# One core: mixture-of-experts slots cut 128, 128 and 80 instead of three times 112, expert 7's first product cut in two, and the first merge put ahead of the last expert outputs

**Trace summary.** How to read it: one execution, slowest core, us unless ns; L and a number is a source line. 1 busy time by engine, 2 the same in 40 slices (tenths; PEclk the granted TensorE clock), 3 DMA queues, 4 the chain that set the end, 5 groups by cost and what they waited for, 6 DMA issues and landing times.

```text
span 1314.0 us, 17857 instructions
## 1 busy us (share of the span) xinstructions
PE 1226.6 (93%) x7234; PEld 643.3 (49%) x7234; DVE 694.6 (53%) x1283; ACT 409.4 (31%) x509; POOL 152.8 (12%) x230
## 2 busy tenths in 40 slices
PE   4999999998399999997899999999999999999994
PEld 1444444454266666664444455555544444444441
DVE  8988885787355555555664333222244434345343
ACT  4333333544254444442555122231221111111110
POOL 2110110133100000001631000000000112112100
PEclk9899999999599999999899999999999999999996
DMA  9600004044877777755642112231123200001001
GB/s 370 244 17 30 33 17 142 33 193 177 295 241 236 237 236 241 240 184 176 218 167 96 65 49 80 65 111 51 48 83 109 97 1 32 32 33 65 33 16 45
DMA packets 53081, 158.89 MB, mean 121 GB/s; under 512 B 6107, under 2 KB 6363, under 8 KB 52993
## 3 DMA queue, kind: packets, MB, share of 16 engines
q1 hardware_dynamic: 35616, 94.04, 20.0%
q0 software_dynamic: 9024, 33.56, 7.3%
q10 hardware_dynamic: 8352, 30.09, 7.1%
HBM read 109.55 MB, written 48.11 MB: 120 GB/s over the span
## 4 chain that ended last, share of the span: by engine, by line
PE 70%; DMA 2%; DVE 1%; ACT 1%; issue 0%; POOL 0%; POOLq 0%; DVEq 0%; SPq 0%
PE ps_e L1215 9%; PE ps_e L1200 9%; PE ps_t L1639 8%; PE ps_t L1664 8%; PE ps_t L1682 8%; PE ps_t L1712 8%; PE ps_t L1674 7%; PE ps_t L1731 7%; PE ps_t L1751 3%; PE ps_e L1185 2%; PE ps_t L1760 1%; PE ps_t L1626 1%; DMA xs<-BIG,place_i 1%; DMA BIG<-results,slot_i 1%; PE ps_t L1721 0%
## 5 line engine op out<-in xcount | busy, mean ns | idle before, releaser
L1215 PE MATMUL ps_e<-BIG 128*112 128x512 f16 x576 | 128.0, 379 | 0.0
L1245 DVE SCALAR_TENSOR_TENSOR BIG<-BIG 128x1024 f16<-128x1024 f32 x68 | 82.3, 1224 | 66.2 <-ACT BIG L1099 65.8
L530 PE MATMUL ps_l<-BIG 128*128 128x512 f16 x480 | 115.6, 393 | 1.1 <-DVE BIG L680 1.1
L1200 PE MATMUL ps_e<-BIG 128*128 128x336 f16 x768 | 113.0, 310 | 1.1 <-ACT BIG L1103 1.0
L1639 PE MATMUL ps_t<-BIG 128*128 128x512 f16 x480 | 107.8, 386 | 1.2 <-issue 1.2
L1712 PE MATMUL ps_t<-BIG,X 128*128 128x512 f16 x480 | 105.2, 379 | 0.0
L1664 PE MATMUL ps_t<-BIG 128*128 128x512 f16 (+1 forms) x576 | 105.1, 344 | 0.0
L1682 PE MATMUL ps_t<-BIG,X 128*128 128x512 f16 x480 | 103.9, 379 | 0.0
L1215 PEld LDWEIGHTS ps_e<-BIG 128*112 128x112 f16 x576 | 73.2, 130 | 45.8
L1200 PEld LDWEIGHTS ps_e<-BIG 128*128 128x128 f16 x768 | 75.4, 99 | 38.9 <-issue 2.5
L572 PE MATMUL ps_l<-BIG 128*128 128x512 f16 x400 | 88.4, 379 | 1.1 <-DVE BIG L816 1.1
(11 more groups left out here) (225 smaller groups left out, 1575.9 us busy)
## 6 DMA issues: line engine op xcount, KB each, us to landing
BIG<-w SPq DMA_DIRECT2D x60, 512.0 KB, 4.2
xs<-BIG SPq DMA_DIRECT2D x3, 3584.0 KB, 31.9
results<-BIG ACTq DMA_DIRECT2D x24, 448.0 KB, 4.1
g_row<-xs ACTq DMA_DIRECT2D x21, 448.0 KB, 4.2
X<-x SPq DMA_DIRECT2D x18, 512.0 KB, 7.3
stage_t<-s SPq DMA_DIRECT2D x32, 256.0 KB, 3.3
rows<-BIG SPq DMA_DIRECT2D x10, 512.0 KB, 2.6
xres<-X ACTq DMA_DIRECT2D x10, 512.0 KB, 5.6
```

The costliest lines, as they stand in the source:

```text
L530: mm = pe.matmul(h_ps[:, h, :], xT[:, j % 2, a, k, :], w[:, k, b, h * HALF:(h + 1) * HALF], start=bool(first and (j or i % 3 == 0)), stop= ...
L1200: mm = pe.matmul(h_ps[m % 2], w1s[:, k, b, f * P:(f + 1) * P], xT[:, e % 2, a, k, :], start=(k == 0 and a + b == 0), stop=(k == KD - 1 and ...
L1215: mm = pe.matmul(y_ps(m)[:, h * HALF:(h + 1) * HALF], hT[:, a, k, i * UNIT:(i + 1) * UNIT], w2s[:, k, b, h * HALF:(h + 1) * HALF], start=( ...
L1245: dve.scalar_tensor_tensor(lo_, src, WS, hi_, ALU.mult, ALU.subtract).then_inc(w_lo, 1)
```

**Timings so far.**

- time, median of 3 runs: 1312.68 us (1311.14 to 1313.59)
- profiled execution, its own time: 1315.7 us
- its span: 1314.0 us
- TensorE busy: 1226.6 us, 93% of the span
- VectorE busy: 694.6 us, 53%
- ScalarE busy: 409.4 us, 31%
- GpSimd busy: 152.8 us, 12%
- mean granted TensorE clock: 0.964 of full

**Computes.**

```python
# layer 0, mixture of experts, on the normalized rows
probs = softmax(einsum('bsd,ed->bse', x, gate_w)); topk_probs, topk_idx = top_k(probs, 2)
h = gelu(einsum('bsd,fed,bske->bskf', x, w1, oh) + take(b1, topk_idx))   # 1024 -> 512
y = einsum('bskf,def,bske->bskd', h, w2, oh) + take(b2, topk_idx)         # 512 -> 1024
out = sum(y * topk_probs[..., None], axis=-2)
# layer 1, two graph layers; deg = number of incoming edges
agg = segment_sum(h[edge_src], edge_dst); mean = agg / max(deg, 1)
h @ W_self + mean @ W_neigh + b          # relu after the first
# whole: x += gnn0(norm(x)); x += moe(norm(x)); x += gnn1(norm(x)); x += ffn1(norm(x))
```

**Change tried.** Slot tiles have 128, 128 and 80 rows in place of three times 112. For expert 0 each slot tile is transposed into PSUM banks of its own, with no wait for the one before to be copied out. The weight loads 4 to 7 of expert 0 are issued behind its slot rows and no longer beside the scatters, and ScalarE and VectorE take the splits of expert 0's second weights and of expert 1's weights later. Expert 7's first product is made for 128 columns, then the outputs of its first slot tile, then the first product for the other 208 columns, then the other two output tiles. The fetches and the merge of node tile 0 come ahead of VectorE's last two `leave`, and the fetches of node tile 1 behind the first normalization; the degree row is copied out behind the first normalization, and the second transposes stand behind both halves of `first(0)`. From the second block of features on, the self and neighbour products stop at column 1250 and leave out the 30 padding columns. The corresponding changes of `rows_in`, `put`, `hidden` and `leave` (rows and columns by slot tile) and of the loop for further passes are left out below.

```diff
@@ -46,10 +46,11 @@
...
-UNIT = 112
-GROUP = 3 * UNIT
+UNITS = [(0, 128), (128, 128), (256, 80)]
+GROUP = 336
...
+REAL = [(0, 512), (512, 512), (1024, NODES - 1024)]
...
@@ -977,13 +978,17 @@
...
-                h_ps = [ps[:, b, 0:GROUP] for b in range(2)]
-                x_ps = [ps[:, 2 + a, :].bitcast(F16)[:, 0:KD * UNIT] for a in range(2)]
+                h_ps = [ps[:, b, :] for b in range(2)]
+                def x_ps(a, e, i):
+                    return ps[:, 2 + a + (0 if e else 2 * i), :].bitcast(F16)[:, 0:KD * UNITS[i][1]]
...
-                    return flat[0:UNIT, (4 + 2 * (m % 2)) * HALF:(6 + 2 * (m % 2)) * HALF]
+                    return flat[0:UNITS[m % 3][1], (4 + 2 * (m % 2)) * HALF:(6 + 2 * (m % 2)) * HALF]
...
@@ -995,6 +1000,12 @@
...
+                ends = {}
+                def columns(m):
+                    return slice(0, GROUP) if m < 28 else slice(0, P) if m < 32 else slice(P, GROUP)
...
@@ -1026,17 +1037,16 @@
...
-                            sp.dma_start(g_row[0:UNIT, i, :].bitcast(F32), xs[i * UNIT:(i + 1) * UNIT, :]).then_inc(g0_in[i], 16)
+                            at, n = UNITS[i]
+                            sp.dma_start(g_row[0:n, i, :].bitcast(F32), xs[at:at + n, :]).then_inc(g0_in[i], 16)
...
-                    sp.wait_ge(front_.sent[5], 32)
-                    weights(4, range(4, 8))
...
-                    weights(4, range(8, 72))
+                    weights(4, range(4, 72))
...
@@ -1054,14 +1064,13 @@
...
-                    pool.wait_ge(stored[0], 16 * 12)
-                    pool.wait_ge(stored[1], 16 * 11)
...
-                            pool.wait_ge(stored[1], 16 * 12)
+                            for s in stored:
+                                pool.wait_ge(s, 16 * 12)
...
@@ -1100,71 +1107,99 @@
...
                     def store(m):
                         act.wait_ge(y_out, m + 1)
-                        act.dma_start(results[m * UNIT:(m + 1) * UNIT, :], y32[0:UNIT, m % 2, :]).then_inc(stored[m % 2], 16)
+                        at, n = UNITS[m % 3]
+                        at += m // 3 * GROUP
+                        act.dma_start(results[at:at + n, :], y32[0:n, m % 2, :]).then_inc(stored[m % 2], 16)
                     def work(q0):
...
                             put(0, i)
-                            if i == 0:
-                                bias(0)
-                                bias(1)
+                        bias(0)
+                        for i in range(3):
                             rows_in(1, i)
-                        for q in range(4, 8):
-                            split(q, q0)
-                        for e in range(8):
+                        split(4, q0)
+                        split(5, q0)
+                        for e in range(7):
                             s = 8 * e + 8
...
                                 act.wait_ge(b1_in, 16)
-                            hidden(e, 0)
+                            hidden(4 * e)
                             if e:
                                 store(3 * e - 1)
-                                if e < 7:
-                                    bias(e + 1)
-                            split(s, q0)
-                            split(s + 1, q0)
-                            hidden(e, 1)
-                            split(s + 2, q0)
-                            hidden(e, 2)
-                            split(s + 3, q0)
-                            hidden(e, 3)
+                                bias(e + 1)
+                                split(s, q0)
+                                split(s + 1, q0)
+                            else:
+                                split(6, q0)
+                                split(7, q0)
+                            hidden(4 * e + 1)
+                            if e:
+                                split(s + 2, q0)
+                            else:
+                                bias(1)
+                            hidden(4 * e + 2)
+                            if e:
+                                split(s + 3, q0)
+                            hidden(4 * e + 3)
                             for i in range(3):
-                                if e + 1 < 8:
-                                    put(e + 1, i)
-                                    rows_in(e + 2, i)
-                                split(s + 4 + i, q0)
+                                put(e + 1, i)
+                                rows_in(e + 2, i)
+                                for q in (s + 4 + i,) if e else range(8 + 3 * i, min(11 + 3 * i, 16)):
+                                    split(q, q0)
                                 if i:
                                     store(3 * e + i - 1)
-                            split(s + 7, q0)
+                            if e:
+                                split(s + 7, q0)
+                        for f in range(4):
+                            hidden(28 + f)
+                            if f == 0:
+                                store(20)
+                            split(64 + f, q0)
+                        split(68, q0)
+                        split(69, q0)
+                        for f in range(4):
+                            hidden(32 + f)
+                            if f == 0:
+                                store(21)
+                            if f < 2:
+                                split(70 + f, q0)
+                    def last_stores():
+                        store(22)
                         store(23)
+                    ends["stores"] = last_stores
                     work(4)
...
                         with act.Fori(1, passes) as p:
+                            last_stores()
                             act.sem_inc(arrived, 1)
...
@@ -1173,46 +1208,48 @@
...
                 def _(pe):
                     def turn(e, i):
-                        m = 3 * e + i
+                        m, n = 3 * e + i, UNITS[i][1]
                         if e:
...
                         for a, free in ((0, x_hi), (1, x_lo)):
-                            if m:
+                            if e:
                                 pe.wait_ge(free, m)
                             for k in range(KD):
-                                mm = pe.transpose(x_ps[a][:, k * UNIT:(k + 1) * UNIT], g_row[0:UNIT, i, a * D + k * P:a * D + (k + 1) * P], ident[0:UNIT, 0:UNIT])
+                                mm = pe.transpose(x_ps(a, e, i)[:, k * n:(k + 1) * n], g_row[0:n, i, a * D + k * P:a * D + (k + 1) * P], ident[0:n, 0:n])
                         mm.then_inc(x_turned, 1)
                     def first(e, q0):
-                        w1s = W[e % 2][0]
                         if 8 * e + 4 > q0:
...
                         for f in range(4):
-                            m = 4 * e + f
-                            if m >= 2:
-                                pe.wait_ge(gelu_ok, m - 1)
-                            for k in range(KD):
-                                for b, a in ((0, 0), (0, 1), (1, 0)):
-                                    mm = pe.matmul(h_ps[m % 2], w1s[:, k, b, f * P:(f + 1) * P], xT[:, e % 2, a, k, :],
-                                                   start=(k == 0 and a + b == 0), stop=(k == KD - 1 and b == 1))
-                            mm.then_inc(h_ok, 1)
+                            product(e, 4 * e + f)
+                    def product(e, m):
+                        w1s, some, f = W[e % 2][0], columns(m), m % 4
+                        if m >= 2:
+                            pe.wait_ge(gelu_ok, m - 1)
+                        for k in range(KD):
+                            for b, a in ((0, 0), (0, 1), (1, 0)):
+                                mm = pe.matmul(h_ps[m % 2][:, some], w1s[:, k, b, f * P:(f + 1) * P], xT[:, e % 2, a, k, some],
+                                               start=(k == 0 and a + b == 0), stop=(k == KD - 1 and b == 1))
+                        mm.then_inc(h_ok, 1)
                     def second(e, i, q0):
-                        w2s, m = W[e % 2][1], 3 * e + i
+                        w2s, m, (at, n) = W[e % 2][1], 3 * e + i, UNITS[i]
                         if i == 0:
...
                         for k in range(4):
-                            if i == 0:
-                                pe.wait_ge(h_lo, 4 * e + k + 1)
+                            if i == 0 or (e == 7 and i == 1):
+                                pe.wait_ge(h_lo, 4 * e + 4 * i + k + 1)
                             for a, b in ((0, 0), (0, 1), (1, 0)):
                                 for h in range(2):
-                                    mm = pe.matmul(y_ps(m)[:, h * HALF:(h + 1) * HALF], hT[:, a, k, i * UNIT:(i + 1) * UNIT], w2s[:, k, b, h * HALF:(h + 1) * HALF],
+                                    mm = pe.matmul(y_ps(m)[:, h * HALF:(h + 1) * HALF], hT[:, a, k, at:at + n], w2s[:, k, b, h * HALF:(h + 1) * HALF],
                                                    start=(k == 0 and a + b == 0), stop=(k == 3 and a == 1))
```

(133 more changed lines are left out.)

**Forecast.** The prediction took TensorE to set the time almost everywhere, except in a few gaps. Its gains, 2.1 + 2.0 + 12.0 + 3.9 - 0.5 = 19.5 us, gave a forecast of 1293.5 us, range 1288 to 1300.

**Effect.** Faster: a run takes 1.5% less time than it did.

The changed kernel takes 1293.45 us (median of 4 runs, 1292.71 to 1294.23) against 1313.13 us before (1311.14 to 1313.98): a ratio of 0.9852, 95% interval 0.9835 to 0.9869, or 19.7 us less. The prediction gave 1293.5. Its profiled execution has a span of 1292.5 us with a mean granted clock of 0.977; TensorE is busy for 1218.9 us (1226.6 before).

A forecast was written before the change was run, and what follows sets the result against it.

The forecast's parts named there:

- the start: Start of the experts: two of TensorE's waits go, 2.1 us, and the last scatter ends 2.0 us sooner; 4.1 us together.
- the boundary with the split's cost: Expert 7 into the tail: 12.0 us net gain less 0.5 us for splitting expert 7's first product; 11.5 us together.
- The slower kernel that it named as the danger: Expert 0's late weight splits and fetches make TensorE wait at expert 1 and the second merge; near 1317 us, chance 0.03.
- its wait at the second merge: Tail, in the feared slower case: late fetches make TensorE wait again at the second merge; no size of its own.
- transposes with PSUM banks of their own: Start of expert 0: two of three slot-tile transposes no longer wait for ScalarE's copies, about 1.05 us each; 2.1 us gained.
- scatters without weight loads beside them: Ahead of expert 0: four weight loads start behind the slot rows, so the last scatter ends an estimated 2.0 us sooner.
- The experts' end, the first product of the tail: Expert 7 into the tail: earlier fetch, TensorE itself last until about 616, first product near 619.5; starts 12 us earlier.
- The clock behind it: Tail's first product: 24 matmuls that took 7.95 us run at full clock; 2.8 us gained.
- The second transposes: Tail, behind both halves of the first product: waits for the second merge and the copies show; 2.8 us lost.
- The narrower products: Self and neighbour products: 30 columns dropped in 7 x 24 and 7 x 20 products; 3.9 us saved.
- The split's cost: Expert 7's first product in two parts: 96 more short matmuls with own weight loads, ScalarE's splits come close; 0.5 us lost.

**Why the total was right and its terms were not.**

The main cause of the measured outcome is that TensorE waits less, and runs less at half clock, at the two ends of the expert stage. Of the 21.5 us between the two profiled spans, 10.0 lie between the last scatter and the end of expert 0's first product, 6.1 between the start of expert 7's first product and the end of the first half of node tile 1's product in the tail, 3.9 in the narrower self and neighbour products, and 0.7 in experts 0 to 6, not traced to a cause; 0.9 lie ahead of the change. The medians are 19.7 us apart. The prediction's total of 19.5 us (from 1312.68 to 1293.5; measured 1293.45) met this by luck: it had 4.1 us for the start, too small by 6, and 11.5 for the boundary with the split's cost, too large by 5. The slower kernel that it named as the danger, with TensorE waiting at expert 1 for weight halves made later, did not come: the stretch of experts 0 to 6 takes 207.2 us, and 207.9 before. Of its wait at the second merge a part came, 4.35 us in another place, as told below.

**The start of the experts: two terms too small, and one left out.** The prediction allowed 2.1 us for transposes with PSUM banks of their own and guessed 2.0 us for scatters without weight loads beside them. Measured, from the issue of the last scatter:

- To the first transposes it takes 7.1 us in place of 12.0, so the freed scatters gave 4.9 us. The last scatter landed after 3.52 us, and after 8.28 before. With the loads alone put back it took 8.78 us, and the kernel 1299.35 us, 5.9 more. The profile before had shown this and the guess didn't use it: the median of its 20 scatters is 3.6 us, the last one stands at 8.28, and four 512 KB loads were issued from 332.4 us on, ahead of it. The Trainium skill's page "DMA: Bandwidth & Descriptors", section "Issuing engines are not separate DMA queues", says that transfers of whichever engine run on the same 16 DMA engines and interleave; by that rule these loads and scatters share them, and the trace agrees, 3.5 us against 8.8.
- From the first transposes to the first product it takes 5.3 us in place of 8.2: 2.9 us, by the prediction 2.1. The two waits were 1.10 us each; the other 0.7 us are the transposes themselves (4.46 us against 4.98) and a shorter wait for the last copy.
- The first product takes 13.85 us in place of 16.13: 2.3 us that the prediction left out. Before, TensorE worked at a granted clock of 0.50 (1.2 GHz) up to 360 us of the span, more than 4 us into the product, and at 1.00 (2.4 GHz) from 361 on; after, it is at 1.00 from 346, before the product begins. Windows of 1 us, two of the kernel before and one of the kernel after (each row: window, its length, busy time of each engine with its instructions, granted clock, DMA share, GB/s):

```profile
core 0: us, PE busy (x) PEld busy (x) DVE busy (x) ACT busy (x) POOL busy (x), PEclk, DMA share, GB/s
359.00:360.00 1.00, 1.00 (x5) 0.56 (x4) 1.00 (x1) 0.43 (x1) 0.00 (x0) 0.50 0.85 297
361.00:362.00 1.00, 1.00 (x10) 0.69 (x8) 0.26 (x1) 0.34 (x1) 0.00 (x0) 1.00 0.91 272
...
346.00:347.00 1.00, 0.21 (x6) 0.07 (x2) 0.56 (x2) 1.00 (x2) 0.00 (x0) 1.00 1.04 414
```

  Each part was missed where it was taken away: with the loads put back the product took 15.72 us, with the shared banks put back 15.32 us and the kernel 1298.38. Both together do not assure it: in the run with ScalarE's copies moved ahead in the tail, which had both, the third slot tile's rows came 0.83 us late and the product took 16.18 us.

**The experts' end, the first product of the tail: right but for small waits.** The prediction had the first fetch come early through the split of expert 7's product, TensorE itself last, and the first product of the tail 12 us earlier. Counted from the start of expert 7's first product, it came at 40.8 us in place of 51.8: 11.0 us, the split's own cost included. TensorE wasn't quite last: its degree product waited 1.70 us for VectorE, which now takes the outputs out of PSUM behind the merge (1.43 us before). The split is what counts. With expert 7's product whole and the merge still first, the kernel took 1299.65 us, 6.2 more, and this stretch was as long as before, 70.8 us against 71.0. With the split kept and the merge behind the last output tiles the kernel took 1294.28 us, 0.8 more, and this stretch 66.6 us against 64.85.

**The clock behind it: mis-sized.** The prediction gave 2.8 us for 24 matmuls at full clock that had taken 7.95 us. TensorE waited 2.31 us for the copies of the transposes; the 48 matmuls then took 12.06 us where 10.36 is full speed, 1.7 lost, so 1.1 was gained. The wait alone doesn't explain the loss: with the weight loads put back, the same wait of 2.31 us stood there and the 48 matmuls took 10.52 us.

**The second transposes: wrong in kind.** The prediction let 2.8 us come back, as waits for the second merge and for the copies of the transposes. It was 6.0 us: a wait of 4.35 us, and 1.6 us because the half product behind it took 6.77 us in place of 5.18. The wait has two parts: 1.92 us for the copies, and 2.3 us for ScalarE's program, in which the third normalization (621.93 to 624.26) stands ahead of these copies, so that they began at 624.17 though the transposes had ended at 621.9. The transposes themselves didn't wait: the low half of node tile 1 was there at 620.5. But the third normalization did, as ScalarE had sat idle for 2.17 us before it. GpSimd issues two fetches, from 617.05 to 619.34, between the values for node tile 1 and those for node tile 2, and followed back over them this chain starts at the second merge. With the copies alone moved ahead of the normalization, the wait was 1.67 us and the half product took 5.34 us. With the transposes put back between the halves the kernel took 1294.65 us, 1.2 more, and the wait stood ahead of the transposes. 11.0 + 1.1 - 6.0 = 6.1 us, as measured.

**The narrower products: right.** 7 x (12.98 - 12.68) + 7 x (10.82 - 10.57) = 3.9 us, as predicted from 30 columns in 308 matmuls. The first block, which keeps its columns, still takes 12.98 and 10.82 us.

**The split's cost: close.** The four 128-column blocks and the four of 208 took 6.0 and 8.6 us, 14.6 where one product of 336 takes 13.7; the prediction had 0.5 us, and 0.49 of the measured 0.9 us is a wait for ScalarE's gelu.

**What stays open.** Why the clock rose before the product in one order and 3 to 4 us into it in two others isn't settled, nor why it fell behind a wait of 2.31 us in one trace and not in another; the runs show it, and no run takes the clock apart from the waits. The place of the merge, the place of the second transposes and ScalarE's order in the tail each changed the time by 1.2 us or less, which the runs don't tell from nothing. The later weight splits and the slot tiles of 128, 128 and 80 rows were not tried by themselves.

**What to carry to other kernels.**

When a transfer on the critical path takes much longer than the median of its kind (8.28 us against 3.6), look at what else is in flight and move what isn't needed yet; one run with the loads put back will price it. When work that covered a gap is moved, follow every engine's program through the gap: here ScalarE's next step in program order, harmless under 5 us of matmuls, became the longest part of a new wait, and GpSimd's two fetches stood in the chain ahead of it. A total that comes true says nothing of its terms; only landmarks in both traces do.

**What the runs showed of the hardware.**

- After a pause TensorE's matmuls were slow in some cases and not in others. The 24 matmuls of a half product took 5.34 us behind waits of 1.67 and 1.85 us, at full clock (2.4 GHz); behind waits of 2.31 and 4.35 us the clock fell to half (1.2 GHz) and they took 7.03 and 6.77 us. The degree product took 5.57 us behind 1.70 us and 7.25 us behind 2.57 and 2.66 us. Where the clock fell, a wait cost 1.4 to 1.7 us more than itself in these cases. The length of the wait doesn't decide it alone: the 48 matmuls of the tail's first product stand behind 2.31 us of waiting in the kernel after and took 12.06 us; in the kernel with the weight loads put back, whose tail is the same, they took 10.52 us:

```profile
616.14 10.52 PE L1712 MATMUL ps_t<-BIG 128*128 128x512 f16 x48 [2.31 <-ACT BIG L1605]
```

  In windows of 2 us of the kernel after, around its wait of 4.35 us, with the same columns:

```profile
624.00:626.00 2.00, 0.00 (x0) 0.00 (x0) 1.85 (x3) 2.00 (x4) 0.84 (x1) 0.93 0.95 284
626.00:628.00 2.00, 1.77 (x5) 0.70 (x6) 1.97 (x5) 1.52 (x3) 0.93 (x1) 0.50 0.94 363
628.00:630.00 2.00, 2.00 (x8) 0.73 (x7) 2.00 (x4) 0.84 (x1) 1.66 (x4) 0.71 0.08 31
```

- GpSimd's small power operation on 128 values takes 0.56 us as a rule and took 1.49 us at 614.30, while VectorE's merge with two operands in SBUF ran from 614.09 to 616.76; at 599.26, while VectorE took outputs out of PSUM with one operand in SBUF, it took 0.56; the operation behind the slow one took 0.99 in place of 0.27 us. Both stood in the chain from the second merge to the new wait of 4.35 us. The Trainium skill's page "GPSIMD Engine Reference", section "1. Specifications", says that GpSimd's SBUF interfaces are shared with VectorE, with contention when VectorE reads two inputs from SBUF; the trace agrees.
